# Preparing the quantised weights of two feed-forward sections inside the attentions before them, and joining two blocks of the eight-bit section

### What does this kernel compute?

```python
def _act_fake_quant(x, clip_factor):
    scale = jax.nn.sigmoid(clip_factor) * jnp.max(jnp.abs(x)) / QMAX
    return jnp.clip(_ste_round(x / scale), -QMAX - 1.0, QMAX) * scale
def _weight_fake_quant(w):
    scale = jnp.max(jnp.abs(w), axis=1, keepdims=True) / QMAX
    return jnp.clip(_ste_round(w / scale), -QMAX - 1.0, QMAX) * scale
xq = _act_fake_quant(x, clip_x[0])
gate = jnp.einsum('bsh,ih->bsi', xq, _weight_fake_quant(w_gate))
up = jnp.einsum('bsh,ih->bsi', xq, _weight_fake_quant(w_up))
h = _act_fake_quant(jax.nn.silu(gate) * up, clip_down[0])
return jnp.einsum('bsi,hi->bsh', h, _weight_fake_quant(w_down))
...
def weight_quant(w):
    scale = 1.0 / jnp.clip(jnp.mean(jnp.abs(w)), 1e-05)
    q = jnp.clip(jnp.round(w * scale), -1.0, 1.0) / scale
```

### Which lines change?

What is done to the weights of L0f and L1f moves into the attentions ahead, in pieces.

- In L0a, GpSimd zeroes the padding of the weight tiles at the start; VectorE takes the largest magnitude of one 128 x 256 piece of gate and up (of 128 x 768 of down, twice) at the end of each step from the third sequence on (`row_max`, 14 pieces, piece `k` in the step of sequence `k + 2`); ScalarE adds up the ternary weights in four instructions of 1024 columns at the end of its steps 13 to 16 (`add_up`). SP starts three transfers a step, not two.
- L0f starts with one scale and one reciprocal over all 14 columns. ScalarE scales the six gate pieces ahead of LayerNorm's square root, then up and down, then the two exponentials. One matmul pair more spreads the ternary sums, and `q3.factors` makes the ternary scale there.
- The first two blocks of L0f are one: there is no barrier between them; the eight transposes of `x` and their copies are put in pairs ahead of the first four groups of pass 0; the loop is written out; the Silu table is loaded once, ahead of the first pass. The normalised `x` lies in the last two rows of `h`.
- In L1a, VectorE rounds one 128 x 256 piece of the ternary weights at the end of each of the 16 steps: three instructions that wait for each other (`round`).
- L1f has no block of its own for the weights. PE transposes them at the start of the section's one block, ScalarE copies them off after its table load.

```diff
@@ -537,7 +537,7 @@
                 if kind != MIXED and not later:
                     sweep(sp, step)
                 elif later:
-                    share = -(-len(later) // NB)
+                    share = max(3, -(-len(later) // NB))
                     for b in range(-2, NB - 2):
                         step(FixedStep(b, NB))
                         for dst, src, what in later[(b + 2) * share:(b + 3) * share]:
+                if kind == PLAIN:
+                    beside[0].gpsimd(pool)
+                    if kind == PLAIN:
+                        if isinstance(st, FixedStep) and NB - 3 <= st.b <= NB:
+                            beside[1].add_up(act, g, st.b - NB + 3)
+                    if kind == PLAIN:
+                        if cur and (not isinstance(cur.b, int) or cur.b >= 2):
+                            beside[0].row_max(dve, g, cur.b - 2)
+                    if kind == PRUNED and cur:
+                        beside.round(dve, cur.b)
...
+    def gpsimd(self, pool):
+        pool.memset(self.rows[F0 % P:P, FC0 - 1, :], 0.0).then_inc(self.s_zero, 1)
+        pool.wait_ge(self.s_zero, 1)
+        pool.memset(self.rows[F0 % P:P, 2 * FC0 - 1, :], 0.0).then_inc(self.s_zero, 1)
+        pool.wait_ge(self.s_zero, 2)
+        pool.memset(self.down[:, :, F0:FC0 * P], 0.0).then_inc(self.s_zero, 1)
+        pool.wait_ge(self.s_zero, 3)
...
+    def row_max(self, dve, g, k):
+        if isinstance(k, int) and k == 0:
+            arrived(dve, g, "L0_ffn")
+            dve.wait_ge(self.s_zero, 3)
+        dve.tensor_reduce(self.top[:, bass.ds(k, 1)], self.chunk(k), AX.X, ALU.max, apply_absolute_value=True)
+
+    def factors(self, dve):
+        dve.tensor_scalar(self.scale, self.top, 1.0 / QMAX, 1e-37, ALU.mult, ALU.max).then_inc(self.s_scale, 1)
+        dve.wait_ge(self.s_scale, 1)
+        dve.reciprocal(self.inv, self.scale).then_inc(self.s_inv, 1)
...
+    def add_up(self, act, g, n):
+        if n == 0:
...
+        src = self.rows[:, n * NB // 4:(n + 1) * NB // 4, :].rearrange("p k n -> p (k n)")
+        act.activation(self.junk, src, ACT.Abs, accum_out=self.sums[:, n % 2, n // 2:n // 2 + 1]).then_inc(self.s_sum, 1)
...
+    def factors(self, dve, total, s, n):
+
+        dve.tensor_scalar(self.mean, total, 1.0 / (4 * D * D), 1e-5, ALU.mult, ALU.max).then_inc(s, 1)
+        dve.wait_ge(s, n + 1)
+        dve.reciprocal(self.inv, self.mean.unsqueeze(2).to_broadcast([P, 2, NB // 2]))
+
+    def round(self, dve, k):
+        row, scale = self.rows[:, k, :], self.inv.rearrange("p w k -> p (w k)")[:, bass.ds(k, 1)]
+        dve.tensor_scalar(row, row, scale, MAGIC, ALU.mult, ALU.add).then_inc(self.s_scaled, 1)
+        dve.wait_ge(self.s_scaled, k + 1)
+        dve.tensor_scalar(row, row, MAGIC + 1.0, MAGIC - 1.0, ALU.min, ALU.max).then_inc(self.s_clipped, 1)
+        dve.wait_ge(self.s_clipped, k + 1)
+        dve.tensor_scalar(self.rounded[:, k, :], row, MAGIC, None, ALU.subtract)
...
-                    dve.memset(w["gate"][F0 % P:P, FC0 - 1, :], 0.0)
-                    dve.memset(w["up"][F0 % P:P, FC0 - 1, :], 0.0)
-                    dve.memset(w["down"][:, :, F0:FC0 * P], 0.0).then_inc(s_w, 1)
-                    dve.wait_ge(s_w, 1)
-                    ln.vector_start(dve)
-                    for n, (name, out) in enumerate((("gate", sg), ("up", su), ("down", sd))):
-                        dve.tensor_reduce(iw[n][:, :], w[name], AX.X, ALU.max, apply_absolute_value=True).then_inc(s_w, 1)
-                        dve.wait_ge(s_w, 2 * n + 2)
-                        dve.tensor_scalar(out[:, :], iw[n][:, :], 1.0 / QMAX, 1e-37, ALU.mult, ALU.max
-                                          ).then_inc(s_w, 1)
-                        dve.wait_ge(s_w, 2 * n + 3)
-                        dve.reciprocal(iw[n][:, :], out[:, :]).then_inc(s_iw, 1)
...
         h = sec.sb("h", [P, FC0, NB * P])
+
+        xn_all = h[:, FC0 - 2:FC0, :].rearrange("p f (b d) -> p (f b) d", d=D)
         ga = sec.sb("silu_gate", [P, 3, BANK])
...
+                for n in range(2):
+                    mm = pe.matmul(banks[6][:, D:D + 2], g.onesP[:, :], q3.sums[:, n, :], start=(n == 0), stop=(n == 1))
+                mm.then_inc(s_row_ps, 1)
...
+                def turn_x(t):
+                    if t % 2 == 0:
+                        pe.wait_ge(s_xq, t // 2 + 1)
+                    pe.wait_ge(s_t_sb, NL + max(t - 1, 0))
+                    for m in range(4):
+                        b, c = 2 * t + m // 2, m % 2
...
+                for i in range(NG):
                     for f in range(FC0):
                         k = f % 3
-
-                        pe.wait_ge(s_free, FC0 * i - FC0 + f + 1)
+                        if i == 0 and f < NG:
+                            turn_x(2 * f)
+                            turn_x(2 * f + 1)
+                        if i == 0 and f == 0:
+                            pe.wait_ge(s_t_sb, NL + 2)
+                        elif FC0 * i + f >= 3:
+                            pe.wait_ge(s_h, FC0 * i + f - 2)
                         for m, n in enumerate(("gate", "up")):
...
-                with act.Fori(1, NG + 1) as i:
+                arrived(act, g, "L0_ffn")
...
+                act.wait_ge(q8.s_inv, 1)
+                put_magic(0, FC0)
+                ln.scalar_start(act)
+                put_magic(FC0, 2 * FC0)
+                put_magic(2 * FC0, 2 * FC0 + DC)
+                act.activation(act_scale[:, 0:1], w["clip_x"], ACT.Exp, scale=-1.0).then_inc(s_sc, 1)
+                act.activation(act_scale[:, 1:2], w["clip_down"], ACT.Exp, scale=-1.0).then_inc(s_sc, 1)
+
...
+                for k, (_, dst) in enumerate(lots):
+                    ps = banks[k % 6][:, 0:3 * P]
+                    take_off(k, dst, ps if k < 8 else ps.rearrange("p (m n) -> p m n", m=3))
+                load_table(act, g, ACT.Silu)
+                for i in range(NG):
                     for f in range(FC0):
-                        act.wait_ge(s_free, FC0 * i - FC0 + f + 1)
-                        act.wait_ge(s_gu_ps, FC0 * i - FC0 + f + 1)
+                        if i == 0 and f < NG:
+                            for t in (2 * f, 2 * f + 1):
+                                take_off(NL + t, xqT[:, :, 2 * t * P:(2 * t + 2) * P]
+                                         .rearrange("p c (b n) -> p b c n", b=2),
+                                         banks[6 + t % 2][:, :].rearrange("p (b c n) -> p b c n", b=2, c=2))
+                        n = FC0 * i + f
+                        if n >= 3:
+                            act.wait_ge(s_h, n - 2)
+                        act.wait_ge(s_gu_ps, n + 1)
                         act.activation(ga[:, f % 3, :], banks[2 * (f % 3)][:, :], ACT.Silu,
-                                       scale=sg[:, f:f + 1]).then_inc(s_silu, 1)
+                                       scale=sgu[:, f:f + 1]).then_inc(s_silu, 1)
...
+                q8.factors(dve)
+                ln.vector_start(dve)
...
+                q3.factors(dve, banks[6][:, D:D + 2], s_wst, 0)
...
+                dve.tensor_scalar(sgu[:, :], q8.scale[:, 0:2 * FC0], act_scale[:, 4:5], None, ALU.mult
+                                  ).then_inc(s_sc, 1)
+                dve.wait_ge(s_sc, 8)
...
-                            mm = pe.transpose(flat[k % 6][:, :].bitcast(BF16)[:, m * P:m * P + P],
-                                              lots[k][0][m], g.identb[:, :])
-                        mm.then_inc(s_t_ps, 1)
...
-                    for n in range(2):
-                        dve.tensor_reduce(wsum[:, n:n + 1], w[f"w{n + 1}"], AX.XY, ALU.add,
-                                          apply_absolute_value=True).then_inc(s_ws, 1)
-                    dve.wait_ge(s_wps, 1)
-
-                    dve.tensor_scalar(wmean[:, :], H[1][0][:, 0:2], 1.0 / (F * D), 1e-5, ALU.mult,
-                                      ALU.max).then_inc(s_wst, 1)
-                    dve.wait_ge(s_wst, 1)
-                    dve.reciprocal(winv[:, :], wmean[:, :]).then_inc(s_wst, 1)
-                    dve.wait_ge(s_wst, 2)
-                    for n in range(2):
-                        src = w[f"w{n + 1}"]
-                        rounded(dve, wq[n][:, :, :], src, src, winv[:, n:n + 1], s_wst, 2 + 3 * n, (-1.0, 1.0))
-                        dve.memset(g.pad[0:1, n:n + 1], 0.0).then_inc(s_wq, 1)
-
...
@@ -1434,6 +1466,10 @@
                 ln.scalar_start(act)
 
                 act.activation(warm[:, :], g.eps[:, :], ACT.Gelu)
+                for k in range(len(lots)):
+                    act.wait_ge(s_t_ps, k + 1)
+                    act.copy(lots[k][1], flat[k][:, :].bitcast(BF16)[:, 0:4 * P]
+                             .rearrange("p (m n) -> p m n", m=4)).then_inc(s_t_sb, 1)
...
             @block.tensor
             def _(pe):
+                for k in range(len(lots)):
+                    for m in range(4):
+                        mm = pe.transpose(flat[k][:, :].bitcast(BF16)[:, m * P:m * P + P],
```

(36 more changed lines are left out.)

254 lines of the change are left out of this document (99 added, 155 removed).

### What did one profiled run look like?

How to read it: one execution, slowest core, us unless ns; L and a number is a source line. 1 busy time by engine, 2 the same in 40 slices (tenths; PEclk the granted TensorE clock), 3 DMA queues, 4 the chain that set the end, 5 groups by cost and what they waited for, 6 DMA issues and landing times. The chain is left out here.

```text
span 1221.3 us, 28171 instructions
## 1 busy us (share of the span) xinstructions
PE 1012.2 (83%) x9188; PEld 824.7 (68%) x9188; DVE 902.4 (74%) x2501; ACT 754.7 (62%) x2798; POOL 237.0 (19%) x423
## 2 busy tenths in 40 slices
PE   3999956567999953666999987999998993888885
PEld 3788834246888841455777767999997992666664
DVE  4788877875888867996677764656655894788884
ACT  2788766596888844996677763212212552688884
POOL 1233200002222201334232210000000110333331
PEclk8899987958999995889899998999998996799998
DMA  7231000000000000002332000000000000000002
GB/s 241 73 109 60 18 1 1 0 0 19 17 15 13 10 1 0 1 0 86 75 87 73 13 6 1 1 0 0 0 1 19 27 27 1 1 2 0 0 1 70
DMA packets 44426, 32.64 MB, mean 27 GB/s; under 512 B 16184, under 2 KB 43456, under 8 KB 44352
## 3 DMA queue, kind: packets, MB, share of 16 engines
q1 hardware_dynamic: 44352, 31.72, 8.7%
HBM read 23.32 MB, written 2.10 MB: 21 GB/s over the span
## 5 line engine op out<-in xcount | busy, mean ns | idle before, releaser
L781 ACT ACTIVATE L1a_pr<-L1a_scores,L1a_nm 128x128 f32<-128x128 f32 x256 | 93.1, 417 | 4.2 <-DVE L1a_nm L852 3.5
L781 ACT ACTIVATE L2a_pr<-L2a_scores,L2a_nm 128x128 f32<-128x128 f32 x256 | 90.9, 392 | 5.8 <-DVE L2a_nm L852 5.8
L781 ACT ACTIVATE L0a_pr<-L0a_scores,L0a_nm 128x128 f32<-128x128 f32 x256 | 90.9, 392 | 4.2 <-DVE L0a_nm L852 4.2
L781 ACT ACTIVATE L3f_pr<-L3f_scores,L3f_nm 128x128 f32<-128x128 f32 x256 | 90.5, 404 | 3.2 <-DVE L3f_nm L852 3.2
L781 ACT ACTIVATION_READ_ACCUMULATOR L1a_pr<-L1a_scores,L1a_nm 128x1 f32 x256 | 65.4, 255 | 0.0
L781 ACT ACTIVATION_READ_ACCUMULATOR L3f_pr<-L3f_scores,L3f_nm 128x1 f32 x256 | 62.6, 245 | 0.0
L2102 POOL TENSOR_TENSOR x_all<-x_all,L3a_xnorm 128x256 f32<-128x256 f32 x16 | 11.9, 741 | 253.6 <-DVE L3a_nm L2121 253.6
L852 DVE TENSOR_REDUCE L2a_nm<-L2a_scores 128x4 f32<-128x512 f32 x64 | 42.2, 682 | 25.3 <-PE L2a_scores L642 25.3
L1746 PE MATMUL L2f_inner<-L2f_taT,L2f_loraBT 128*128 128x128 f32 x512 | 59.7, 275 | 0.9 <-DVE L2f_hs L1898 0.9
L1735 PEld LDWEIGHTS L2f_inner<-L2f_xTb,L2f_wiT 128*128 128x128 f32 x512 | 58.3, 192 | 1.5 <-ACT L2f_loraBT L1702 1.2
L1735 PE MATMUL L2f_inner<-L2f_xTb,L2f_wiT 128*128 128x128 f32 x512 | 58.6, 275 | 0.9 <-ACT L2f_loraBT L1702 0.9
(11 more groups left out here) (565 smaller groups left out, 3040.1 us busy)
## 6 DMA issues: line engine op xcount, KB each, us to landing
setup_ctx_nat<-in_ctx SPq DMA_DIRECT2D x4, 512.0 KB, 5.6
x_all<-in_x SPq DMA_DIRECT2D x1, 2048.0 KB, 12.5
L0a_ctxT<-ctxT_all SPq DMA_DIRECT2D x16, 128.0 KB, 2.0
L_ffn_w<-in_L_ffn_w SPq DMA_DIRECT2D x2, 1024.0 KB, 6.3
L1a_ctxT<-ctxT_all SPq DMA_DIRECT2D x16, 128.0 KB, 2.0
L2a_ctxT<-ctxT_all SPq DMA_DIRECT2D x16, 128.0 KB, 2.0
L3a_mem<-in_ctx SPq DMA_DIRECT2D x16, 128.0 KB, 2.1
out<-x_all SPq DMA_DIRECT2D x1, 2048.0 KB, 7.5
```

The source lines that it names most:

```text
L781: ex = act.activation(pr[q.s][:, j, h, :], S[j][:, h * P:h * P + P], ACT.Exp, bias=nm[q.s][:, j, h:h + 1], scale=-1.0, accum_out=ls[q.s][: ...
```

### What were the times without the change?

| | us |
|---|---|
| three runs | 1224.97, 1223.34, 1224.48 (median 1224.48) |
| the profiled execution | 1223.16 |
| its span | 1221.3 |
| mean granted TensorE clock of the span | 0.916 |
| busy in the span: PE, DVE, ACT, POOL | 1012.2, 902.4, 754.7, 237.0 |

### What was expected?

The attentions were taken as bound by PE, L0f's product loop as running at VectorE's pace, L1f's opening as VectorE alone on weights. Terms -18.2, -6.1 and +4.0 sum to -20.3, giving 1202.9, stated as 1204, range 1198 to 1211.

### What happened to the run time?

The kernel now needs 1.5% less time.

| | before | changed |
|---|---|---|
| median of four runs, us | 1224.43 | 1206.84 |
| lowest to highest | 1223.34 to 1224.97 | 1202.21 to 1209.96 |
| ratio of the times, 95% interval | | 0.9854 (0.9821 to 0.9887) |
| profiled execution, its span | 1223.16, 1221.3 | 1207.3, 1205.3 |
| mean granted clock of the span | 0.916 | 0.927 |

The change takes off 1.5%. The forecast was 1204 in a range of 1198 to 1211.

What follows compares the result with a forecast made beforehand.

Steps and rivals of the forecast that it cites:

- the prediction's own signs of being wrong: L1a growing by over 8 us or not at all, L1f's copies holding VectorE up, or PEclk below 1 in the product loop.
- L1f's head: Start of L1f: the weights' block and its barrier go, and ScalarE's eight copies fit with 0.4 us to spare; -18.2 us.
- L0a: First attention: most magnitude pieces and sums hidden in pauses, the tail sticking out 0.2 to 1.3 us; +0.5 us taken.
- L0f up to the rounding of x: Start of L0f: VectorE's memsets and big reductions go, so rounding starts near 192.5, not 196.50; -4.0 us.
- The wait for the square root: L0f: VectorE newly waits some 2 us, since ScalarE scales six gate pieces ahead of the root.
- the 0.8 us booked for scale, wait and row: L0f before the rounding: ternary scale and one more wait add 0.5, PE's row of scales up to 0.3 late.
- The join: L0f's first two blocks made one: earlier first product, slower pass 0, 0.6 us off the other three passes; -2.1 us.
- L1a: Second attention: rounding delays VectorE's chain 1.03 us a step, waits absorb 0.87, 12 steps lose 0.25, tail 1.0; +4 us.
- the sentence that put 0.1 us on the exponentials' lateness: L1a: exponentials 0.65 us late, delaying ScalarE's copy ahead of PE's third transposes by another 0.1.
- The second of the rivals: L1a: rounding costs the step 0.5 to 0.8 us, by waits or late ScalarE copies; 1208 to 1213 us; 18%.
- The rival of the low clock in the joined block: L0f: PE idles between pairs of transposes, so passes run at 1.2 GHz; +5 to +10, 1209 to 1214 us; 7%.
- The slower rival: L1a: rounding widens PE's pauses and TensorE falls to clock 0.50; slower than before, 1235 us with six such steps; 2%.

Runs made afterwards that it cites:

- e_upfront: Changed kernel with all eight transposes and copies of x ahead of the first group of products, still in the joined block; 1210.35 us.
- e_spread: Changed kernel with the three rounding instructions of an L1a step spread over three places where VectorE waited; 1198.16 us.
- e_recips: Changed kernel with ScalarE's copy of the reciprocals in L1a put ahead of its second group of exponentials; 1200.62 us.

### Why the prediction held, and where it didn't

The sum of the forecast was -20.3, the measured span is 16.0 shorter, and the forecast's time lies 2.8 and 5.9 us under the two medians of the changed kernel. That the first lies close is partly luck: two steps erred by 5 and by 3 us in opposite ways. By the prediction's own signs of being wrong one came true: L1a grew by over 8 us.

- **L1f's head: -18.2, measured -18.6.** Right by its steps: the copies end 0.5 us earlier than worked out and fit with 0.47 to spare. The statistics, now in one piece, take 1.17 where they took 1.48, which is most of the rest.
- **L0a: +0.5, measured +0.4** at VectorE's last statistics (172.06 to 172.43), in the first trace. Other traces of the same code have 170.26 to 173.52 there, by TensorE's clock, so this agreement is luck.
- **L0f up to the rounding of x: -4.0, measured -5.1.** The wait for the square root was right (2.36 against some 2). Too dear were the extras behind it: of the 0.8 us booked for scale, wait and row, 0.2 came (2.37 us from the column maximum to the rounding, 2.14 before), and the written-out loop gave 0.6 and not 0.3. The row of scales was in time in the first trace and 0.87 late in the second, so that item depends on the clock.
- **The join: -2.1, measured -4.1 in the first trace.** The first product came 5.4 us after the first transpose (5.7 said). Pass 0 took 10.4 and not 11.3, since the groups from the fourth on no longer wait. The other passes take 7.53 and not 8.03, a gain of 0.5 and not 0.2 in each: 0.28 at the seam of two passes, where the wait of 0.20 stood, and 0.11 ahead of each of the two maxima of a pass, which start 2.09 us behind the first of their three products and not 2.20. Of the 4.1, 1.1 is the interleaving (`e_upfront`); how the rest divides between the barrier, the table loads and the loop was not tested.
- **L1a: +4.0, measured +9.2.** This is the step that failed, in its size and its chain. The delay of 1.03 us was right to the hundredth, and what VectorE's waits absorb of it nearly so (0.94, and 0.87 forecast). The mistake is the sentence that put 0.1 us on the exponentials' lateness. I had followed VectorE's own chain to PE, in which the column sums are 0.09 late. I had the other branch in one clause, "behind it the exponentials are 0.65 late" (0.59 measured), and looked only at the next thing behind them, the copy ahead of the third transposes. ScalarE's copy of the reciprocals stands behind the first eight exponentials and feeds VectorE's output. The timeline of before has the three rows, in the step of the earlier trace rows:

```profile
345.90 0.37 ACT L781 ACTIVATE L1a_pr<-L1a_scores,L1a_nm 128x128 f32<-128x128 f32 x1
...
348.66 0.41 ACT L806 COPY L1a_rT<-L1a_values 128x256 f32<-128x256 f32 x1
...
349.14 0.41 DVE L937 TENSOR_TENSOR L1a_oT<-L1a_values,L1a_rT 128x256 f32<-128x256 f32 x1
```

  The output shows no wait, but the copy had ended only 0.07 earlier (348.66 + 0.41), and PE's projection follows at 349.60 without a pause: there was next to no slack, and of 0.59 us of lateness some 0.5 had to come out at PE. The second of the rivals, 0.5 to 0.8 a step, is what happened in L1a, by its second mechanism (ScalarE), not by the waits between the three instructions; PE is stopped once a step in the main, and the time stayed under that rival's 1208 to 1213 because L0f gave more than forecast.
- **The loop's end: not booked.** The loop holds two steps, and four of the steps are longer by 0.35 than the one before, 1.4 us of the 9.2. In such a step the reciprocals start 0.50 us behind the subtraction, 0.21 in the others (359.48 and 359.69 above):

```profile
348.85 0.29 DVE L1146 TENSOR_SCALAR f_rounded<-L_ffn_w_w  x1
...
349.35 0.26 DVE L864 RECIPROCAL L1a_rlz<-L1a_ls 128x16 f32<-128x16 f32 x1 [0.20 <-issue]
```

- **The rival of the low clock in the joined block** did not come: pass 0 started at 0.50, the passes ran at 1.00, though PE waits for VectorE between groups (grouped waits, 205 to 226 us):

```profile
PE L0f_bank L1221 <- DVE L0f_h L1310: 5.6, 6, 1.0
```

  The Trainium skill ("TensorE: Matmul & The Clock Gate", on psum-queue depth-cycling) tells of a clock that goes up and down with such pauses; this trace doesn't agree. **The slower rival** did not come either: the clock of L1a stayed at 1.00 with PE busy 93%.
- The Trainium skill's fixed cost for each instruction that reads SBUF ("VectorE: DVE Perf Modes", section on the TRN2 errata) is in the traces: the 48 instructions are busy 0.92 us a step, 14.7 us, where six took 7.5. But `e_spread` shows that this didn't matter; where they stood did.

### What carries over to other kernels?

Work put into another section's pauses can cost nothing or more than half of its length, by where it stands: the same three instructions a step cost 9.2 us in one place, 2.8 in another and 0 in a third. Before placing them, list for the instruction behind them every engine that waits for it, and follow each engine's queue, in its order, to the next thing that the bottleneck needs; the branch to look at is the one in which no wait is recorded because the data came a few hundredths earlier. An engine that "waits nowhere" in the trace may be exactly on time.

### What did the runs show of the hardware?

- The end of a hardware loop lengthened the step by 0.35 us with short instructions on both sides of it on VectorE, and by nothing with the value bias, which waits for PE, ahead of it: 10.28 and 10.63 in turn with the rounding last, 9.94 and 9.93 with the value bias last. The trace shows 0.20 us of it as idle ahead of the reciprocals, with no releaser.
- Three dependent VectorE instructions of 256 columns take 1.03 us from start to the next instruction's start, 0.92 of it busy.
- TensorE's clock at the start and the end of an attention is not the same from run to run: from 30 to 38 us of the span it was 0.60 in the first trace of the changed kernel and 1.00 in `e_recips`, and the last statistics of L0a came at 172.43 and at 170.26. The last output projection of L0a took 1.13 us at clock 1.00 and 2.07 at 0.50.
